# Who issues the last spectra: SyncE's transfers at the end of the forward transform shared out to GpSimd and ScalarE

## The chip, the cores and the metric

One Trainium2 chip, all 8 cores. Each core runs the same program on its own share: layer 0's forward transform is computed by every core over all images, everything behind it is for the core's own eight depth planes. The metric is the device time in microseconds of the slowest core, as a median over runs.

## What is computed

Input `x` is 64 x 64 x 64 positions with 32 channels. Four layers follow, each `x = x + layer(group_norm(x))`. Layer 0, the one in which the change lies, is a spectral convolution in three dimensions:

```python
X = jnp.fft.rfftn(x, s=(127, 127, 127), axes=(0, 1, 2), norm='ortho')
oc1 = jnp.einsum('dhwi,iodhw->dhwo', X[:m1, :m2, :m3, :], w1s)   # and three more corners
y = jnp.fft.irfftn(out_ft, s=(127, 127, 127), axes=(0, 1, 2), norm='ortho')[:64, :64, :64]
```

with 16 modes per axis and corner, and complex weights of 32 x 32 x 16 x 16 x 16 for each of the four corners. Layers 1 to 3 (splines per channel, a 3 x 3 convolution with signs, a spectral convolution in two dimensions) come later and are not touched.

## The kernel before

The kernel has three stages, each in a Block of its own in which every engine has a program (SyncE `sp`, ScalarE `act`, GpSimd `pool`, VectorE `dve`, TensorE `pe`). The engines meet at the end of a Block (it appears in the trace as line 269 for the first stage), so the next stage begins when the last of them is there.

**Forward stage** (`phase_forward`, line 263). The 64 depth planes are taken two at a time: 32 pairs, `NP`. For each pair SyncE loads 1 MB of `x`, VectorE takes the statistics (L445), ScalarE and GpSimd subtract the mean (L381, L406), TensorE transforms over height (L508), ScalarE evicts in three parts (L370, `keep_rows`), TensorE transforms over width (L519), and VectorE scales the result into one of four buffers `Z` (L434); `s_z` counts these. Every step of the engines' loops takes one pair, and pair n reaches `Z` in step n + 3.

The spectra must end in `L0.modes`, one SBUF tile with other partitions than `Z` has. Pairs 0 to 23 go through DRAM: `store` (L297) writes them to `spectra`, and `read_back` (L212) brings a quarter of the pairs back in four cuts of 512 KB; the twelve cuts stand at the steps in `READ_AT` (12 to 15, 20 to 23, 28 to 31). The last eight pairs (`MOVED = 8`) go straight from `Z` to `modes` by `move` (L309): for one pair and one sign four transfers of 32 KB, so eight for a pair. SyncE issues them all but the second sign of pairs 30 and 31, which ScalarE issues behind its loop.

In the same stage SyncE also loads the first weights: half products 0 to 4 in pieces of 512 KB at steps of its loop (`PIECE_AT`, and three places near the end for half 4), half 5 in four pieces after its loop, when the buffers of the normalised images are free. Its last act in the stage is `moved_in(sp, NP - 2)`: it waits until the transfers of pairs 24 to 29 have landed, because the buffers `Z` are given away at the end of the stage.

**Depth stage** (`phase_depth`, line 537). SyncE first loads half 6 in four pieces, then half u = 7 to 63, 2 MB each, into a ring of five buffers, each as soon as the product that used the buffer is done (`sp.wait_ge(s_mm, before + 1)`); for half 7 that is product 0. GpSimd and VectorE clear two tiles (L605, L657), wait in `all_in` for every transfer into `modes`, and copy one mode at a time to `B.t` (L610, L660). TensorE transforms over depth (L679), ScalarE and VectorE keep the operands (L618, L662, L666), TensorE multiplies with the weights (L698), VectorE takes out the wanted sums (L649, L654), and TensorE goes back over depth (L710).

The order on each queue is that of the program: an instruction that waits holds up all behind it on its engine.

Of the kernel before, what the change touches and what calls it, by code (L numbers as in the profile page):

```python
# [23 lines left out]
NP = D // PAIR  # L24
# [27 lines left out]
class Places:  # L52


    def __init__(self, nc, ctx, tag, side=None):
        self.nc, self.ctx, self.tag, self.side = nc, ctx, tag, side
# [129 lines left out]
class Layer0:  # L186
# [6 lines left out]
    ZBUFS, MOVED = 4, 8  # L193

    def __init__(self, nc, ctx, once, weights):
        pl = Places(nc, ctx, "L0")
        self.weights = weights

        self.modes = pl.sb("modes", [128, KW * 1024])
        self.modes_in, self.moved = pl.sem("modes_in"), [pl.sem(f"moved{p}") for p in range(self.ZBUFS)]  # L200
        self.w_buf = [pl.sb(f"w{p}", [128, 4096]) for p in range(self.RING)]

        right = Places(nc, once, "L0", side="right")
        self.once = [right.sb(f"once{p}", [128, 4096]) for p in range(self.FIRST - self.RING)]
        self.w_in = [pl.sem(f"w_in{p}") for p in range(self.FIRST)]
        self.fd, self.ed = pl.sb("fd", [128, 128]), pl.sb("ed", [128, 2, 128])
        self.diag = pl.sb("diag", [128, 8])
        self.tables_in = pl.sem("tables_in")
        self.z_out = [pl.sem(f"z_out{p}") for p in range(self.ZBUFS)]
        self.read = 0  # L210
# [23 lines left out]
    def moved_in(self, eng, pairs):  # L234

        for p in range(self.ZBUFS):
            ours = [n for n in range(NP - self.MOVED, pairs) if n % self.ZBUFS == p]
            eng.wait_ge(self.moved[p], 16 * 8 * len(ours))

    def place(self, half):  # L240

# [21 lines left out]
def phase_forward(nc, x, consts, spectra_dram, l0):  # L263
# [5 lines left out]
    with ExitStack() as ctx:  # L269
        pl = Places(nc, ctx, "A")  # L270
# [6 lines left out]
        ZBUFS = l0.ZBUFS  # L277
# [17 lines left out]
        READ_AT = {hi + 4 + cut: (hi - l0.QUARTER, hi, cut) for hi in (8, 16, 24) for cut in range(4)}  # L295

        def store(eng, n, signs):  # L297

            p, (quarter, at) = n % ZBUFS, divmod(n, l0.QUARTER)
            eng.wait_ge(s_z, 2 * (n + 1))  # L300
            for sign in signs:
                for ri in range(2):
                    lo = sign * 64 + ri * 32
                    dst = spectra_dram[quarter, ri, at * PAIR:(at + 1) * PAIR, :, sign]
                    eng.dma_start(dst.rearrange("d k f -> k d f"),
                                  Z[p][lo:lo + 32, :, sign:sign + M].rearrange("k d h a g -> k d (h a g)")
                                  ).then_inc(z_out[p], 16)

        def move(eng, n, sign):  # L309

            eng.wait_ge(s_z, 2 * (n + 1))
            for ri in range(2):
                lo = sign * 64 + ri * 32
                for d2 in range(PAIR):
                    row = l0.row_of(n * PAIR + d2, ri)
                    dst = l0.modes[row:row + 1, :].rearrange("o (k f) -> o k f", k=32)
                    eng.dma_start(dst[:, :, sign * 256:sign * 256 + 256],
                                  Z[n % ZBUFS][lo:lo + 32, d2, sign:sign + M].rearrange("k h a g -> k (h a g)")
                                  ).then_inc(l0.moved[n % ZBUFS], 16)

        @block.sync
        def _(sp):
            def load(s):
                sp.dma_start(X[s % BUFS], xv[s]).then_inc(x_in[s % BUFS], 16)

            load(0)
            sp.dma_start(st.avg[:], consts["avg"]).then_inc(st.avg_in, 16)
            load(1)
            for dst, name in ((fh, "fh0"), (fw, "fw0")):
                sp.dma_start(dst[:], consts[name]).then_inc(s_const, 16)  # L330
            load(2)
            for s in range(STEPS):
                if s + 3 < NP:
                    if s + 3 >= BUFS:
                        for e in s_xn.values():
                            sp.wait_ge(e, s + 3 - BUFS + 1)
                    load(s + 3)
                if s == 4:
                    for dst, name in ((l0.fd, "fd0"), (l0.ed, "ed0"), (l0.diag, "diag8")):
                        sp.dma_start(dst[:], consts[name]).then_inc(l0.tables_in, 16)  # L340
                if NP - 2 <= s <= NP:
                    for e in s_xn.values():
                        sp.wait_ge(e, NP - 3)
                    for piece in ((0,), (1,), (2, 3))[s - NP + 2]:
                        l0.load_piece(sp, l0.EARLY, piece)
                if 3 <= s < NP + 3 - l0.MOVED:
                    store(sp, s - 3, (0, 1))
                if s >= NP + 3 - l0.MOVED:
                    for sign in (0, 1) if s - 3 < NP - 2 else (0,):
                        move(sp, s - 3, sign)  # L350
                if s in PIECE_AT:
                    l0.load_piece(sp, *PIECE_AT[s])
                if s in READ_AT:
                    lo, hi, cut = READ_AT[s]
                    l0.read_back(sp, spectra_dram, lo, hi, cut, 4)
            for e in s_xn.values():
                sp.wait_ge(e, NP)
            for piece in range(l0.PIECES):
                l0.load_piece(sp, l0.RING, piece)
            l0.moved_in(sp, NP - 2)  # L360

        @block.scalar
        def _(act):
            def keep_rows(n, b):

                lo, hi = BANKS[b]
                act.wait_ge(s_h, len(BANKS) * n + b + 1)
                if b == 0 and n >= 2:
                    act.wait_ge(s_w, n - 1)
                act.activation(rows[n % 2][:, lo:hi].rearrange("p g r n -> p (g r n)"),  # L370
                               P_h[b][:, 0:(hi - lo) * 2 * PAIR * KHP], ACT.Copy).then_inc(s_rows, 1)

            for s in range(NP + 1):
                if s >= 1:
                    keep_rows(s - 1, 0)
                if s < NP:
                    act.wait_ge(st.s_mean, s + 1)
                    if s >= 2:
                        act.wait_ge(s_h, len(BANKS) * (s - 1))
                    for g in range(ON_ACT):  # L380
                        ins = act.activation(XN[s % 2][:, g * 128:g * 128 + 128].rearrange("p (c w) -> p c w", c=2),  # L381
                                             X[s % BUFS].rearrange("p (w g c) -> p g c w", g=G, c=2)[:, g],
                                             ACT.Identity, bias=st.minus_mean[s % 2][:, g:g + 1])
                    ins.then_inc(s_xn["act"], 1)
                if s >= 1:
                    keep_rows(s - 1, 1)
                    keep_rows(s - 1, 2)
            for n in (NP - 2, NP - 1):
                move(act, n, 1)

        @block.gpsimd
        def _(pool):
            def root(n):

                pool.wait_ge(st.s_turn, n + 1)
                if n >= 4:
                    pool.wait_ge(st.s_rstd, PAIR * (n - 3))
                pool.tensor_tensor(st.root[n % 4][:], st.turned[n % 2][:, 0:PAIR], st.mhalf[:], ALU.pow).then_inc(st.s_root, 1)

            pool.memset(st.mhalf[:], -0.5).then_inc(st.s_mh, 1)  # L400
            pool.wait_ge(st.s_mh, 1)
            for n in range(NP):
                pool.wait_ge(st.s_mean, n + 1)
                if n >= 2:
                    pool.wait_ge(s_h, len(BANKS) * (n - 1))
                pool.tensor_tensor(XN[n % 2][:, ON_ACT * 128:].rearrange("p (g c w) -> p g c w", c=2, w=W),  # L406
                                   X[n % BUFS].rearrange("p (w g c) -> p g c w", g=G, c=2)[:, ON_ACT:],
                                   st.minus_mean[n % 2][:, ON_ACT:].unsqueeze(2).unsqueeze(3)
                                   .broadcast_to([128, G - ON_ACT, 2, W]), ALU.add).then_inc(s_xn["pool"], 1)
                if n >= 1:  # L410
                    root(n - 1)
            root(NP - 1)

        @block.vector
        def _(dve):
# [1567 lines left out]
```

## Time and profile before

| | us |
|---|---|
| median of 3 runs | 911.93 |
| lowest, highest | 908.92, 919.97 |
| profiled execution | 906.97 |
| its span on the slowest core (3) | 905.0 |
| spans of all cores | 889.4 to 905.0 |

How to read it: the profiled execution is one run, and its span runs from the first to the last instruction of core 3; all rows below are from that core. Busy shares over the span are TensorE 74%, VectorE 65%, ScalarE 38%, GpSimd 20%; but the stages have different limits, so these averages say little. The forward stage takes the first 217 us, the depth stage lasts to about 610, and the later layers take the rest. Issuing a DMA takes time on the queue that issues it; it is not counted as busy, but stands in the order of time as "SPq", "ACTq", or on GpSimd as an instruction of its own.

### The profile page before, as it was taken

Reading aid. Unit: us, or ns where it says so; the run is one execution under the profiler, and the core shown is the slowest. Engines: PE = TensorE matmul, PEld = TensorE weight load, DVE = VectorE, ACT = ScalarE, POOL = GpSimd, SP = SyncE. Lnnn points to the kernel's source line nnn. Section 1 sums busy time; section 2 is a strip of 40 time slices with the busy share of each in tenths; the row PEclk is TensorE's granted clock in tenths of the full one; section 3 lists DMA queues with packets and bytes.
Section 4 is the critical chain, followed back from the end, with each engine's and each line's share of the span. In section 5 each row is a group of like instructions: output and inputs, shape, how many; then the busy total and the mean of one; then the engine's idle time right before and its main releaser. Section 6 shows DMA issues by size and latency. Waiting matters only on the chain. (4 is left out here: it accounts for less than half of the span.)

```text
span 905.0 us, 19014 instructions; the slowest of 8 cores (889.4 to 905.0 us)
## 1 busy us (share of the span) xinstructions
PE 672.2 (74%) x7530; PEld 467.1 (52%) x7530; DVE 586.4 (65%) x1621; ACT 344.9 (38%) x639; POOL 180.8 (20%) x174
## 2 busy tenths in 40 slices
PE   2999999992875556566565666555789999889777
PEld 2999999992543323333333333324434444456667
DVE  5799999962884436755755548543798687753313
ACT  2788877760311101111111100101487657752221
POOL 2455555541110000000000000000641223210000
PEclk9999999996987667877868876676899999998988
DMA  8688999978899999999999999934663617443443
GB/s 267 207 291 273 326 325 327 305 205 249 286 323 319 321 337 337 339 343 339 336 333 340 343 338 336 346 133 137 195 169 106 170 42 179 129 145 71 119 130 153
DMA packets 57671, 225.52 MB, mean 249 GB/s; under 512 B 19072, under 2 KB 37504, under 8 KB 43888
## 3 DMA queue, kind: packets, MB, share of 16 engines
q1 hardware_dynamic: 49792, 213.82, 73.7%
q0 software_dynamic: 2464, 6.23, 2.5%
q10 hardware_dynamic: 5328, 4.26, 1.6%
q8 instruction: 60, 0.98, 0.4%
q14 instruction: 27, 0.22, 0.1%
HBM read 189.24 MB, written 15.73 MB: 226 GB/s over the span
## 5 line engine op out<-in xcount | busy, mean ns | idle before, releaser
L698 PE MATMUL B_pm<-L_w,B_sz 128*32 128x256 f32 x1984 | 174.8, 514 | 134.3 <-DMA L_w<-in_L_conv_w 128.7
L698 PEld LDWEIGHTS B_pm<-L_w,B_sz 128*32 128x32 f32 x1984 | 78.6, 139 | 212.4 <-issue 103.2
L649 DVE TENSOR_TENSOR B_cross<-B_pm,L_diag 128x1024 f32<-128x1024 f32 x64 | 78.4, 1225 | 140.4 <-PE B_pm L698 139.1
L508 PE MATMUL A_ph<-A_fh,L_once 128*128 128x68 f32 x1024 | 128.7, 281 | 0.0
L508 PEld LDWEIGHTS A_ph<-A_fh,L_once 128*128 128x128 f32 x1024 | 126.5, 198 | 2.6
L618 ACT ACTIVATE B_sz<-B_pd 32x256 f32<-32x256 f32 x128 | 47.8, 374 | 206.2 <-PE B_pd L679 203.5
L654 DVE TENSOR_REDUCE B_r<-B_cross 128x128 f32<-128x1024 f32 x64 | 78.1, 1220 | 2.2
L610 POOL COPY B_t<-L_modes 128x512 f32<-128x512 f32 x30 | 17.5, 613 | 303.8 <-PE B_pd L679 303.8
L519 PE MATMUL A_pz<-A_rows,A_fw 128*128 128x272 f32 x256 | 67.5, 407 | 0.5 <-ACT A_rows L370 0.5
L1297 ACT ACTIVATE C_square<-C_wk,K_shut 128x2048 f32<-128x2048 f32 x32 | 63.1, 1995 | 7.3 <-DVE C_wk L1447 7.3
L618 ACT ACTIVATE B_y<-B_py 128x128 f32<-128x128 f32 x32 | 8.9, 277 | 141.6 <-PE B_py L710 141.3
L1679 PE MATMUL C_pu<-C_square,K_cb 128*32 128x512 f32 x384 | 53.0, 621 | 11.9 <-DVE C_ub L1460 11.9
L370 ACT ACTIVATE A_rows<-A_ph 128x340 f32<-128x340 f32 (+1 forms) x96 | 43.9, 468 | 44.3 <-PE A_ph L508 44.3
L666 DVE COPY B_sz<-B_pd 32x256 f32<-32x256 f32 x120 | 50.8, 423 | 5.0 <-PE B_pd L679 1.4
L1686 PE MATMUL C_pf<-C_square,K_ca 128*32 128x512 f32 x384 | 52.3, 612 | 0.0
L519 PEld LDWEIGHTS A_pz<-A_rows,A_fw 128*128 128x128 f32 x256 | 47.1, 194 | 8.8 <-ACT A_rows L370 0.7
L381 ACT ACTIVATE L_once<-L_once,A_minus_mean 128x128 f32<-128x128 f32 x112 | 46.7, 504 | 11.8 <-DVE A_minus_mean L476 11.8
L679 PE MATMUL B_pd<-L_fd,B_t 128*128 128x128 f32 x256 | 39.7, 318 | 14.7 <-DVE B_t L660 14.7
L445 DVE BATCH_NORM_STATS2 A_bn<-L_once 128x6 f32<-128x128 f32 x224 | 44.6, 278 | 8.9 <-DMA L_once<-in_x 8.9
L679 PEld LDWEIGHTS B_pd<-L_fd,B_t 128*128 128x128 f32 x256 | 36.6, 228 | 25.6 <-issue 25.6
L406 POOL TENSOR_TENSOR L_once<-L_once,A_minus_mean 128x1024 f32<-128x1024 f32 x14 | 35.0, 2502 | 45.3 <-DVE A_minus_mean L476 45.3
L1447 DVE TENSOR_SCALAR C_wk<-C_copies,K_low,K_high 128x2048 f32<-128x2048 f32 x32 | 43.7, 1395 | 0.0
(174 smaller groups left out, 1009.1 us busy)
## 6 DMA issues: line engine op xcount, KB each, us to landing
L_w<-in_L_conv_w SPq DMA_DIRECT2D x57, 2048.0 KB, 27.9
L_once<-in_x SPq DMA_DIRECT2D x14, 1024.0 KB, 10.1
L_w<-in_x SPq DMA_DIRECT2D x12, 1024.0 KB, 10.6
L_w<-in_L_conv_w SPq DMA_DIRECT2D x20, 512.0 KB, 7.3
A_x<-in_x SPq DMA_DIRECT2D x6, 1024.0 KB, 11.3
spectra<-A_z SPq DMA_DIRECT2D x96, 64.0 KB, 6.6
L_modes<-spectra SPq DMA_DIRECT2D x12, 512.0 KB, 7.8
C_copies<-C_xt SPq DMA_DIRECT2D x40, 128.0 KB, 4.1
```

Source lines behind the costliest of these rows:

```text
L381: ins = act.activation(XN[s % 2][:, g * 128:g * 128 + 128].rearrange("p (c w) -> p c w", c=2), X[s % BUFS].rearrange("p (w g c) -> p g c w ...
L508: ins = pe.matmul(P_h[b][:, (g - lo) * width:(g - lo + 1) * width], XN[n % 2][:, g * 128:g * 128 + 128], fh[:, :], start=True, stop=True)
L519: ins = pe.matmul(P_z[n % 2][half][:, 0:8 * PAIR * KHP], fw[:, ri, :], rows[n % 2][:, half * 8:half * 8 + 8, ri], start=(ri == 0), stop=(r ...
L618: return act.activation(dst, src, ACT.Copy)
L649: dve.tensor_tensor(cross[:], P_m[half][:, :].rearrange("p (n b) -> p n b", b=8), l0.diag[:].unsqueeze(1).broadcast_to([128, 128, 8]), ALU ...
L654: dve.tensor_reduce(R[t % 2][:, 2 * half:2 * half + 2].rearrange("p k s o -> p (k s o)"), cross[:], AX_X, ALU.add).then_inc(s_r, 1)
L666: operands(dve, lambda d, s: dve.tensor_copy(d, s), 1, t // 2 + 1)
L679: ins = pe.matmul(P_d[:, kg * 128:kg * 128 + 128], T[:, 4 * kg:4 * kg + 4].rearrange("p h c -> p (h c)"), l0.fd[:, :], start=True, stop=True)
L698: ins = pe.matmul(P_m[half][kg * 32:kg * 32 + 32, at:at + 256], SZ[kw % 2][:, 2 * half + k2, hh * 4 + kg, 2 * s:2 * s + 2] .rearrange("p r ...
L1297: act.activation(QK[n % 4], WK[n % 3], ACT.Square, bias=shut[:, n % KG:n % KG + 1]).then_inc(s_q, 1)
L1679: ins = pe.matmul(PU[w4 * C:w4 * C + C, :], CB[:, g], QK[n % 4][:, w4 * 512:w4 * 512 + 512], start=(g == 0), stop=(g == KG - 1), tile_posi ...
L1686: ins = pe.matmul(PF[w4 * C:w4 * C + C, :], CA[:, g], QK[n % 4][:, w4 * 512:w4 * 512 + 512], start=(g == 0), stop=(g == KG - 1), tile_posi ...
```

## The change

- SyncE no longer issues the transfers of pairs 29 (eight), 30 and 31 (first sign, four each). GpSimd issues them, after its last own work in the stage: pair 29 first, then pairs 30 and 31. ScalarE keeps the second sign of pairs 30 and 31.
- The four read-backs at steps 28 to 31 go from SyncE's to ScalarE's queue, each at the end of ScalarE's step.
- SyncE goes on to the pieces of weights at once.
- Two new semaphores count GpSimd's transfers; `moved_in` waits for them too: for pair 29's always, for those of pairs 30 and 31 only where all pairs are asked for.

```diff
     def moved_in(self, eng, pairs):
         for p in range(self.ZBUFS):
-            ours = [n for n in range(NP - self.MOVED, pairs) if n % self.ZBUFS == p]
-            eng.wait_ge(self.moved[p], 16 * 8 * len(ours))
+            ours = [n for n in range(NP - self.MOVED, min(pairs, NP - 3)) if n % self.ZBUFS == p]
+            more = [n for n in (NP - 2, NP - 1) if n < pairs and n % self.ZBUFS == p]
+            eng.wait_ge(self.moved[p], 16 * (8 * len(ours) + 4 * len(more)))
+        eng.wait_ge(self.moved_pool[0], 16 * 8)
+        if pairs > NP - 2:
+            eng.wait_ge(self.moved_pool[1], 16 * 4 * (pairs - (NP - 2)))
@@ SyncE's loop
                 if s >= NP + 3 - l0.MOVED:
-                    for sign in (0, 1) if s - 3 < NP - 2 else (0,):
-                        move(sp, s - 3, sign)
+                    for sign in (0, 1) if s - 3 < NP - 3 else ():
+                        move(sp, s - 3, sign, l0.moved[(s - 3) % ZBUFS])
                 if s in PIECE_AT:
                     l0.load_piece(sp, *PIECE_AT[s])
-                if s in READ_AT:
+                if s in READ_AT and s < NP - 4:
@@ ScalarE
                     keep_rows(s - 1, 1)
                     keep_rows(s - 1, 2)
+                if s in READ_AT and s >= NP - 4:
+                    lo, hi, cut = READ_AT[s]
+                    l0.read_back(act, spectra_dram, lo, hi, cut, 4)
             for n in (NP - 2, NP - 1):
-                move(act, n, 1)
+                move(act, n, 1, l0.moved[n % ZBUFS])
@@ GpSimd
             root(NP - 1)
+            for sign in range(2):
+                move(pool, NP - 3, sign, l0.moved_pool[0])
+            for n in (NP - 2, NP - 1):
+                move(pool, n, 0, l0.moved_pool[1])
```

## Rows read from the trace of the kernel before

**Rows 1.** Stretches: busy us (instructions) of PE, PEld, DVE, ACT, POOL; clock, DMA share, GB/s.
```profile
200.00:230.00 30.00, 12.75 (x83) 9.60 (x82) 8.69 (x18) 3.90 (x10) 2.96 (x3) 0.66 0.77 222
300.00:400.00 100.00, 59.10 (x577) 33.70 (x574) 57.75 (x91) 13.90 (x39) 4.68 (x8) 0.72 1.00 335
```

**Rows 2.** Waits from 229 to 610 us: who waited for whom, total, times, longest.
```profile
PE B_pm L698 <- DMA L_w<-in_L_conv_w: 128.7, 42, 6.7
SPq L252 <- PE B_pm L698: 301.7, 51, 12.9
```

**Rows 3.** Order of time, SyncE's queue: start us, us taken, what is issued.
```profile
195.19 4.91 SPq L317 DMA_DIRECT2D L_modes<-A_z  x8
200.26 1.57 SPq L219 DMA_DIRECT2D L_modes<-spectra  x1
201.93 1.14 SPq L255 DMA_DIRECT2D L_w<-in_L_conv_w  x2
203.12 10.61 SPq L317 DMA_DIRECT2D L_modes<-A_z  x16
213.83 5.60 SPq L255 DMA_DIRECT2D L_once<-in_L_conv_w  x8
229.51 4.26 SPq L252 DMA_DIRECT2D L_w<-in_L_conv_w  x2
```

**Rows 4.** Order of time, the other engines around the end of the stage.
```profile
195.00 1.11 DVE L434 TENSOR_TENSOR A_z<-A_pz,A_rstd 128x272 f32<-128x272 f32 x2 [2.23 <-PE A_pz L519]
196.72 0.85 ACT L370 ACTIVATE A_rows<-A_ph 128x340 f32<-128x340 f32 x2
...
197.82 0.69 POOL L398 TENSOR_TENSOR A_root<-A_turned,A_mhalf 128x2 f32<-128x2 f32 x1 [2.17 <-DVE A_turned L469]
...
198.69 0.51 ACT L370 ACTIVATE A_rows<-A_ph 128x408 f32<-128x408 f32 x1 [1.11 <-PE A_ph L508]
...
200.63 1.08 DVE L434 TENSOR_TENSOR A_z<-A_pz,A_rstd 128x272 f32<-128x272 f32 x2 [2.70 <-issue]
...
202.76 6.20 ACTq L317 DMA_DIRECT2D L_modes<-A_z  x8
...
205.45 1.06 DVE L434 TENSOR_TENSOR A_z<-A_pz,A_rstd 128x272 f32<-128x272 f32 x2 [3.33 <-PE A_pz L519]
...
217.09 1.80 POOL L605 MEMSET B_sz<- 128x2048 f32 x1 [18.58 <-POOLq L269]
217.59 1.76 DVE L657 MEMSET B_sz<- 128x2048 f32 x1 [11.07 <-PEq L269]
219.27 0.69 DVE L660 COPY B_t<-L_modes 128x512 f32<-128x512 f32 x2
...
220.11 3.75 PE L679 MATMUL B_pd<-L_fd,B_t 128*128 128x128 f32 x16 [14.75 <-DVE B_t L660]
...
244.86 3.66 PE L698 MATMUL B_pm<-L_once,B_sz 128*32 128x256 f32 x64
```

**Rows 5.** Stretches of 2 us, columns as in rows 1.
```profile
200.00:202.00 2.00, 2.00 (x19) 1.92 (x17) 1.26 (x4) 0.36 (x1) 0.00 (x0) 1.00 0.25 38
...
210.00:212.00 2.00, 0.00 (x0) 0.00 (x0) 0.00 (x0) 0.00 (x0) 0.00 (x0) 0.50 1.14 163
...
214.00:216.00 2.00, 0.00 (x0) 0.00 (x0) 0.00 (x0) 0.00 (x0) 0.00 (x0) 0.50 0.08 18
```

**Rows 6.** GpSimd's copies in the last stage: ns min/median/max; landing in us.
```profile
L1077 POOL DMA_DIRECT2D C_copies<-C_xt x47: 489/496/1412, 638.0 to 763.7; - x47
...
DMA to landing us min/median/max: 2.1/3.6/9.4
```

**Rows 7.** Line 317's issues on ScalarE (ns min/median/max), and landing of all its transfers.
```profile
L317 ACTq DMA_DIRECT2D L_modes<-A_z x8: 510/614/814, 202.8 to 208.4; - x8
...
DMA to landing us min/median/max: 3.4/6.5/8.7
```

**Rows 8.** DMA issues from 203.1 to 205.5 us: KB each, median us to landing.
```profile
L_modes<-A_z ACTq DMA_DIRECT2D x4, 32.0 KB, 8.3
```

More of the change, by code:

```diff
@@ L200, in __init__ @@
         self.modes_in, self.moved = pl.sem("modes_in"), [pl.sem(f"moved{p}") for p in range(self.ZBUFS)]
+        self.moved_pool = [pl.sem(f"moved_pool{e}") for e in range(2)]
         self.w_buf = [pl.sb(f"w{p}", [128, 4096]) for p in range(self.RING)]
@@ L307, in store, with move @@
                                   ).then_inc(z_out[p], 16)
-        def move(eng, n, sign):
+        def move(eng, n, sign, sem):
             eng.wait_ge(s_z, 2 * (n + 1))
@@ L318, in move @@
                                   Z[n % ZBUFS][lo:lo + 32, d2, sign:sign + M].rearrange("k h a g -> k (h a g)")
-                                  ).then_inc(l0.moved[n % ZBUFS], 16)
+                                  ).then_inc(sem, 16)
         @block.sync
```

## The prediction

> **What bounds the kernel now.** I read the stretches of the trace first, then the waits, then the order of time around the seam between the forward transform and the depth stage, because the change touches only that seam. The stretches show the depth stage at a DMA share of 1.00 and 335 GB/s [rows 1]: while the 57 loads of 2048 KB run, transfers are the limit, and one load costs 2.10 MB / 335 GB/s = 6.3 us. The waits say the same from both sides: TensorE waits 128.7 us for weights, and SyncE waits 301.7 us for TensorE to give a buffer back, which costs nothing as long as the transfers behind it are busy [rows 2]. So the depth stage ends when its loads end, and it begins, as far as loads go, with the one for half 7, which needs the first product (half 0) done; SyncE issues it at 229.51 [rows 3]. Whatever moves that instant moves the end of the kernel by the same amount, since nothing after it is touched. The seam has room: the mean share from 200 to 230 us is 0.77, and single stretches of 2 us stand at 0.25 and 0.08 [rows 1, 5].
>
> Now the order of time. The last spectra (pair 31) are ready at 205.45 + 1.06 = 206.5 [rows 4]. ScalarE's eight transfers are issued by 202.76 + 6.20 = 209.0 [rows 4]. SyncE is late: the read-back of 512 KB goes out at 200.26, two pieces of weights at 201.93, and only at 203.12 come the sixteen transfers of pairs 29 (8), 30 (4) and 31 (4), though pair 29 was ready at 196.1 and pair 30 at 201.7 [rows 3, 4]. They take 10.61 us, 0.66 each, to 213.73 [rows 3]. Then four pieces of half 5 (half of the 5.60 us of the row of eight, to 216.7), and the block can end: GpSimd starts its memset at 217.09, VectorE its own at 217.59; VectorE's copy follows at 219.27, at the memset's end, so the landing of the last transfers does not show; TensorE starts at 220.11 [rows 3, 4]. The seam is bound by what SyncE has to issue, not by bytes: a transfer of 32 KB takes about 0.2 us of all engines (32.8 kB / 163 GB/s in the stretch 210 to 212) and 0.66 us of SyncE [rows 3, 5].
>
> **The change part by part.**
> 1. *Sixteen issues leave SyncE* (10.61 us), and with them the last four read-backs (0.5 each, the last 1.57) [rows 3]. SyncE's pair 28 needs 4.91 us from about 193.3 (today 195.19, late by the earlier read-backs), so the two early pieces go out near 198.3 and the four pieces of half 5 from about 199.5 (their wait, ScalarE's and GpSimd's last normalised rows, ends at 196.8) to about 202.5. SyncE is then free 14 us sooner and stops being what ends the block.
> 2. *Read-backs on ScalarE.* Each stands after the step's last evictions. There ScalarE is idle: the pair of evictions ends at 196.72 + 0.85 = 197.57 and the next starts at 198.69, a gap of 1.11 [rows 4]. ScalarE's issue takes 0.51 to 0.81 [rows 7], so three cost nothing; the fourth, if it takes SyncE's 1.57, delays the eviction of pair 31 by 0.45 us, and all behind it. What they wait for are the stores of pair 23, issued in step 26, two steps ahead of the first such read-back; a step lasts 5.6 us (195.00 to 200.63 [rows 4]) and the nearest transfers land in 6.5 [rows 7], so I expect no wait. Price 0, bound 0.45. If this cover were gone at every step it would be under 2 us in all.
> 3. *Sixteen issues on GpSimd.* Its last own work ends at 197.82 + 0.69 = 198.5 [rows 4]. The nearest rows for the price are its copies of the last stage: 0.49 us at the least, 0.50 the median, and 1.41 at the most, which I take for the first after a pause [rows 6]. With these: pair 29 (8) takes 1.41 + 7 x 0.5 = 4.9, from 198.6 to 203.5; pair 30 (4) goes to 205.5, then pair 31 from 206.5: 1.41 + 3 x 0.5 = 2.9, to 209.4. Bounds for one issue are 0.49 and 1.41; I take the median, since such a copy takes a tile of 32 partitions like a transfer of spectra.
> 4. *The landing of the last of them.* Transfers of this line land 3.4 to 8.7 us after issue, median 6.5 [rows 7]; so 212.8 to 218.1, and by the median 215.9. The bytes give the same: SyncE now pushes 1 MB and 2 MB of weights at once next to the 0.5 MB read-back. That is 3.67 MB / 335 = 11.0 us, and 24 transfers of 32 KB are 0.79 MB / 163 = 4.8 us; 15.8 us from about 199, and an assumed microsecond to land, is 215.8. So the weights that start early also stand ahead of the spectra that everyone waits for.
> 5. *What ends the block.* SyncE now waits for pair 29 from GpSimd, landed at about 203.5 + 8.3 = 211.8, 8.3 being what ScalarE's transfers took when two pieces of weights stood ahead [rows 8]; ScalarE is done at 209.0, GpSimd at 209.4. Whether the block's end holds GpSimd until its own transfers have landed no row shows. The trace puts GpSimd's start after the seam down to its own queue at line 269, and not to another engine's [rows 4]; I therefore take that its end has a part of its own and does wait, and keep the other as a rival. Then the block ends at 215.8 + 0.4 (the same 0.4 as between SyncE's last issue, 216.7, and 217.09) = 216.2, against 217.1: **0.9 us sooner**. The memset (1.76), the copy, TensorE's transform and the first product follow as today, the clock too: it was down to 0.50 by 210 and TensorE still idles some 14 us [rows 4, 5].
> 6. *After that.* Half 6 is issued after the seam as today, and the first product from the buffers of halves 5 and 6 is at 244.86 [rows 4], 28 us later; it hides. Load 7 starts 0.9 us sooner, at 228.6. Bounds by the landing alone: 212.8 would give 217.09 - 213.2 = 3.9 sooner, 218.1 would give 1.4 later.
>
> The sum: the profiled execution took 906.97, so 906.1. The runs shown have 908.92, 911.93 and 919.97; with the profiled one the middle of the four is (908.92 + 911.93) / 2 = 910.4, which I take as the kernel's level rather than the median 911.93. Forecast: 910.4 - 0.9 = **909.5 us**.
>
> A rule stands against this change. The rows say that SyncE needs 0.66 us for a transfer which keeps the DMA engines for 0.2 [rows 3, 5], so in this stretch issue is the dearer side. The Trainium skill, "DMA: Bandwidth & Descriptors", section "Issuing engines are not separate DMA queues", says that transfers from several issuers share the same 16 engines and that only sequencer time is saved, "usually small relative to the DMA itself". By that rule alone the time would stay at 910.4; by the row there are up to 10.61 us of issue to save, of which the landing gives most back.
>
> **The rivals.**
> - *The block's end does not wait for GpSimd's landings.* Then it ends with pair 29, by about 212.5, the memset is done by 214.8 beside the transfers in flight, and the copy waits for 215.9 instead of 219.27: 3.4 sooner, 907.0. For it: VectorE has its own wait for all transfers behind the memset, which is the only one the data needs.
> - *Nothing gained: shared transfers.* Two queues more, but the spectra of pair 31 land behind 2 MB of weights, at 217 or later: 910.4 to 911. For it: ScalarE's transfers behind two pieces took 8.3 [rows 8], and now six pieces and a read-back stand there; it is also where the page named above would put the time; against it: the transfers of pair 31 are small, and the queues take turns.
> - *GpSimd's issue is the new bound (slower).* At 1.41 us each, the sixteen end at 198.6 + 22.6 = 221.2; with 3.6 to land [rows 6] and 0.4, the block ends at 225.2, 8 us later: 918.5. It decides from the price at which 198.6 + 16c + 3.6 + 0.4 = 217.1, c = 0.91 us. Against it: half of the 47 copies took under 0.50 [rows 6].
> - *The change doesn't do what it says* would be SyncE still late because its wait for the last normalised rows or for ring space holds it; then half 5 comes later, but it isn't needed until 244.86 [rows 4]: no change.
>
> **How the numbers follow.** Forecast (block waits for landings, landing near 215.8) 0.45; no wait 0.25; nothing gained 0.15; slower by GpSimd's price or by a landing past 218: 0.15. The seam alone: 4.5 us sooner at best (memset done at 214.8, landing before it) to 8 later. One execution and the next differ by more than any of these, 908.92 to 919.97, so I widen for the median: 902 to 916, which leaves out the far part of the slow rival and the upper runs. 2% is 18 us, about what a measurement of this kernel can tell from no change; no case reaches it except by a stall that I can't name: faster 0.01, same 0.96, slower 0.03.
>
> **What would show it.** Right: SyncE's pieces of half 5 near 200 to 203; GpSimd's issues from 198.6 in three groups with about 0.5 each; the seam's memsets at 216 to 217, TensorE's first transform near 219.2 and load 7 near 228.6; the depth stage at share 1.00. Rival one: memsets by 213 and a gap before VectorE's copy. Slower: GpSimd still issuing past 212. Wrong altogether: load 7 moved, but the end of the depth stage not moved with it, or ScalarE's evictions late before 198.

## The result

| | before | after |
|---|---|---|
| median of 11 runs each, us | 911.94 | 918.15 |
| ratio after / before, 95% interval | | 1.0065 (1.0043 to 1.0086) |
| profiled execution, us | 906.97 | 914.23 |
| mean of the 8 cores, from pair 31 ready to VectorE's copy `B_t` ("the seam"), us | 13.0 | 16.9 |
| mean start of load 7, us | 227.6 | 232.7 |

The change makes the kernel 0.65% slower, about 6 us. The forecast was 909.5 (902 to 916): the sign and the range are both missed. The medians are over all runs; the ratio, here and below, is of the fast runs alone, those in which no group of four cores ran at a lower granted clock. The seam is worked out from the order of time of each core: the end of the last `A_z` to the start of VectorE's `B_t`. Load 7 is the first load of 2048 KB in the depth stage. Of its 5.1 us of delay the seam is 3.9; pair 31 itself was ready 1.9 us later in this profile (206.9 against 205.0 on the mean of the cores), and as a kernel without any of the change reaches 206.6 (e12 below), that part isn't shown to be the change's.

The order of time after, SyncE's queue on core 2, the slowest (compare [rows 3]):

```profile
179.20 0.59 SPq L260 DMA_DIRECT2D L_w<-in_L_conv_w  x1
179.84 8.11 SPq L322 DMA_DIRECT2D L_modes<-A_z  x8
188.04 1.05 SPq L260 DMA_DIRECT2D L_w<-in_L_conv_w  x1
189.13 8.45 SPq L322 DMA_DIRECT2D L_modes<-A_z  x8
197.68 0.54 SPq L260 DMA_DIRECT2D L_w<-in_L_conv_w  x1
198.26 8.79 SPq L322 DMA_DIRECT2D L_modes<-A_z  x8
207.15 1.18 SPq L260 DMA_DIRECT2D L_w<-in_L_conv_w  x2
208.42 20.05 SPq L260 DMA_DIRECT2D L_once<-in_L_conv_w  x8
237.03 6.84 SPq L257 DMA_DIRECT2D L_w<-in_L_conv_w  x3
```

Groups of eight spectra take 8.1 to 8.8 us where 4.9 was read before. GpSimd on the same core (compare [rows 4]):

```profile
201.72 6.05 POOL L322 DMA_DIRECT2D L_modes<-A_z  x12
210.07 1.96 POOL L322 DMA_DIRECT2D L_modes<-A_z  x4 [2.30 <-DVE A_z L446]
225.85 1.80 POOL L617 MEMSET B_sz<- 128x2048 f32 x1 [13.82 <-POOLq L274]
```

GpSimd issues fast (6.05 / 12 = 0.50 us each) and is done at 212.0, and then the stage doesn't end for 13.8 us. The DMA issues from 211 to 214 us tell why (KB each, median us to landing; compare [rows 8]):

```profile
L_modes<-A_z ACTq DMA_DIRECT2D x3, 32.0 KB, 13.8
L_modes<-A_z POOLq DMA_DIRECT2D x3, 32.0 KB, 12.0
```

The last spectra, 32 KB each, land 12 to 14 us after issue. The stretches on core 3, after (compare [rows 5]; the columns are those of rows 1):

```profile
208.00:212.00 4.00, 0.00 (x0) 0.00 (x0) 0.00 (x0) 0.00 (x0) 1.66 (x4) 0.79 1.19 210
212.00:216.00 4.00, 0.00 (x0) 0.00 (x0) 0.00 (x0) 0.00 (x0) 0.00 (x0) 0.50 1.16 189
216.00:220.00 4.00, 0.00 (x0) 0.00 (x0) 0.00 (x0) 0.00 (x0) 0.00 (x0) 0.50 0.76 178
...
232.00:236.00 4.00, 3.53 (x46) 2.79 (x47) 3.58 (x7) 1.62 (x5) 0.00 (x0) 1.00 0.31 57
```

The hole of 214 to 216 (share 0.08, [rows 5]) is gone, but what fills it moves only 178 to 210 GB/s. The hole ahead of load 7 (234.5 on this core), when halves 5 and 6 are in and no buffer is free, is not new. The kernel before has it as well, ahead of its load 7 at 229.51:

```profile
228.00:232.00 4.00, 4.00 (x44) 2.69 (x40) 2.44 (x2) 0.43 (x2) 0.43 (x1) 0.81 0.20 68
```

### The profile page after: what moved, and what is told of

It reads as the page before. It is cut to its first block and busy times, and to the rows that moved or that the text cites. A ratio compares the mean times of both kernels' runs of the same rounds, so it can differ in the third digit from the quotient of the medians.

```text
span 912.4 us, 19016 instructions; the slowest of 8 cores (894.2 to 912.4 us)
## 1 busy us (share of the span) xinstructions
PE 673.9 (74%) x7530; PEld 468.4 (51%) x7530; DVE 586.1 (64%) x1621; ACT 345.4 (38%) x639; POOL 188.3 (21%) x190
## 5 line engine op out<-in xcount | busy, mean ns | idle before, releaser
L520 PE MATMUL A_ph<-A_fh,L_once 128*128 128x68 f32 x1024 | 130.6, 283 | 0.0
L520 PEld LDWEIGHTS A_ph<-A_fh,L_once 128*128 128x128 f32 x1024 | 128.6, 201 | 2.7
L691 PEld LDWEIGHTS B_pd<-L_fd,B_t 128*128 128x128 f32 x256 | 36.9, 230 | 31.2 <-issue 31.2
```

The lines of the kernel that those rows point to most:

```text
L520: ins = pe.matmul(P_h[b][:, (g - lo) * width:(g - lo + 1) * width], XN[n % 2][:, g * 128:g * 128 + 128], fh[:, :], start=True, stop=True)
L691: ins = pe.matmul(P_d[:, kg * 128:kg * 128 + 128], T[:, 4 * kg:4 * kg + 4].rearrange("p h c -> p (h c)"), l0.fd[:, :], start=True, stop=True)
```

## The experiments

Each was timed in five rounds against the kernel before. Means are over the 8 cores of one profile. "Landing" is from the end of the last issue to the last landing of the spectra; MB is what a core moved from 170 to 300 us, from the GB/s of its stretches. Pair 31 is ready at 204.7 to 206.9 on these means, in whatever kernel; so the seam, counted from there, is surer than a time counted from the start of the span. The letters (W, R, D, G, T, F, B, Q) name the theories as the expectations state them.

| kernel | seam | landing | MB | ratio (95%) |
|---|---|---|---|---|
| before | 13.0 | 3.2 | 36.3 | 1 |
| after | 16.9 | 12.9 | 35.3 | 1.0065 (1.0043 to 1.0086) |
| e1, after, no wait of GpSimd at the end | 16.1 | 13.2 | 35.1 | 1.0013 (0.9995 to 1.0031) |
| e2, after, half 5 late | 15.3 | 9.8 | 35.4 | 1.0016 (1.0003 to 1.0029) |
| e3, before, read-backs on ScalarE | 17.7 | 5.1 | 34.7 | 1.0066 (1.0041 to 1.0091) |
| e4, only spectra shared | 17.9 | 13.9 | 34.9 | 1.0052 (1.0034 to 1.0070) |
| e5, e4 and half 5 late | 12.8 | 5.6 | 35.7 | 1.0006 (0.9988 to 1.0023) |
| e7, before, half 5 late | 12.0 | 3.1 | 36.3 | 0.9988 (0.9968 to 1.0008) |
| e8, e5, no end wait, weights after landings | 10.7 | 5.9 | 36.0 | 1.0008 (0.9990 to 1.0026) |
| e9, e8 and half 4 late | 8.8 | 4.0 | 35.4 | 1.0021 (1.0001 to 1.0040) |
| e10, after, pieces cut by columns | 16.3 | 10.9 | 35.7 | 1.0019 (1.0001 to 1.0038) |
| e11, e4, cut by columns, no end wait | 16.1 | 13.2 | 35.6 | 1.0031 (1.0005 to 1.0057) |
| e12, before, cut by columns | 12.1 | 3.6 | 36.9 | 0.9964 (0.9944 to 0.9984) |
| e13, before, weights first in one queue | 16.8 | 5.4 | 34.9 | 1.0026 (1.0008 to 1.0045) |
| e14, e4, two of half 5's pieces late | 15.9 | 10.9 | 35.6 | 1.0027 (1.0004 to 1.0050) |
| e15, e12 and half 5 late | 12.4 | 3.9 | 36.7 | 0.9990 (0.9970 to 1.0011) |

**Is it the end of the stage?** e1:

```diff
-        block = ctx.enter_context(nc.Block())
+        block = ctx.enter_context(nc.Block(no_gpsimd_drain=True))   # forward stage only
```

> The changed kernel, but the forward stage's Block ends without GpSimd's drain (GpSimd's own transfers needn't have landed for the stage to end; VectorE and GpSimd still wait for all of them before they read). Measure: the time from the start of the last A_z (pair 31) to VectorE's copy B_t; 13.8 us before, 18 to 19.6 after on six cores. Theory W (the last spectra land late, behind SyncE's pieces of weights): the memset moves up by 5 us or more, then the copy waits for the landings, so the seam shortens by at most the memset, 1.8 us, to 17 or so; time 1.003 to 1.006 of before. Rival D (the stage's end waits for GpSimd's queue, which is the whole loss): the seam falls to 14 or less, and the time to that of before or under it.

The order of time on core 3 of this run:

```profile
203.89 1.96 POOL L322 DMA_DIRECT2D L_modes<-A_z  x4 [2.30 <-DVE A_z L446]
207.84 1.80 POOL L617 MEMSET B_sz<- 128x2048 f32 x1 [1.99 <-POOLq L274]
```
```profile
208.33 1.76 DVE L669 MEMSET B_sz<- 128x2048 f32 x1 [4.73 <-PEq L274]
219.77 0.76 DVE L672 COPY B_t<-L_modes 128x512 f32<-128x512 f32 x2 [9.67 <-DMA L_modes<-A_z]
```

On this core GpSimd's memset starts 2.0 us after its last issue (1.7 to 6.9 over the eight cores) instead of 14.1 (8.6 to 14.1), and well before its last landing: so the end of a Block does hold GpSimd until its own transfers have landed. In the changed kernel and in e2, e4, e5, e10 and e14 VectorE's memset starts 1.4 to 1.5 us after GpSimd's last landing, and GpSimd's own 0.9 to 1.0, on every one of the 48 cores. But in e1 the copy then waits 9.67 us for the same transfers. The mean seam shrinks by 0.8 us only, so by the seam the end wait is a small part and the landing the large one. Load 7 comes 2.6 us later than before, 0.3% of the time, which lies within the interval of the ratio.

The time says more than the seam: 1.0013 against 1.0065 is most of the loss, and W's 1.003 to 1.006 is missed. In e1's profile load 7 is 2.5 us sooner than in the changed kernel's, and 2.2 us of that is pair 31, ready sooner. How much of the 6 us is the end wait is therefore not settled.

**The weights ahead.** e2 leaves the read-backs where the change put them:

```diff
@@ SyncE, forward stage
-            for piece in range(l0.PIECES):
-                l0.load_piece(sp, l0.RING, piece)
@@ SyncE, head of the depth stage
+            for half in (l0.RING, l0.RING + 1):      # half 5, then half 6
```

> The changed kernel, but SyncE issues the four pieces of half 5 at the head of the depth stage, before those of half 6, and so nothing of half 5 ahead of the last spectra. Theory W: the last transfers land 4 to 6 us after issue and no longer 10 to 14; the memsets start 7 to 9 us after pair 31 is ready, the seam is 11 to 13 us against 18 to 19.6, and the time 1 to 2 us under before (ratio 0.998). Rival D (the end of the stage costs what it costs whatever is in the queues): seam unchanged at 18 or more, ratio 1.006. Rival R (ScalarE's read-backs make SyncE late): seam shortens by at most 3 us, ratio 1.003.

Between the two: landing 9.8 instead of 12.9, seam 15.3. Neither the 11 to 13 of the weights alone nor the 18 of rival D. The nearest is rival R, the seam shorter by at most 3 us (it is 1.7). So a second thing is at work.

**The two halves of the change apart.** e3 is the kernel before with `read_back(act, ...)` at steps 28 to 31; e4 is the changed kernel with `if s in READ_AT:` back on SyncE.

> The kernel before with one part of the change: the four late read-backs on ScalarE's queue; all spectra as before. Rival R: SyncE's groups of eight transfers beside them take 8 to 9 us and no longer 5, SyncE's last transfer goes out 3 to 6 us later, and the seam is 16 to 19 us; ratio 1.004 to 1.006. Theory W: the groups may be slower, but the seam stays near 14 and the ratio within 0.002 of 1.

> The changed kernel with the four late read-backs back on SyncE: only the spectra are shared. Theory W: SyncE's pieces of half 5 stand ahead of the last spectra as in the changed kernel, seam 17 to 19 us, ratio 1.004 to 1.006. Rival R: groups of eight back to 5 us, seam 14 or less, ratio 1.000 or under.

Each half alone costs nearly the whole loss. e3, SyncE's queue on core 3:

```profile
179.54 6.16 SPq L317 DMA_DIRECT2D L_modes<-A_z  x8
185.80 0.54 SPq L255 DMA_DIRECT2D L_w<-in_L_conv_w  x1
186.38 9.90 SPq L317 DMA_DIRECT2D L_modes<-A_z  x8
196.38 0.53 SPq L255 DMA_DIRECT2D L_w<-in_L_conv_w  x1
196.95 6.62 SPq L317 DMA_DIRECT2D L_modes<-A_z  x8
203.66 1.15 SPq L255 DMA_DIRECT2D L_w<-in_L_conv_w  x2
204.86 10.27 SPq L317 DMA_DIRECT2D L_modes<-A_z  x16
```

SyncE had four fewer read-backs to issue and was later for it: its last spectra are out at 215.1 (213.7 in [rows 3]), and they land 8 us later than that. On the mean of the cores they are out at 215.4 instead of 212.5, though pair 31 was ready no later. In the changed kernel one issue of SyncE's takes up to 2.4 us at such a place:

```profile
L322 SPq DMA_DIRECT2D L_modes<-A_z x10: 590/591/2379, 178.6 to 189.1; - x10
```

(core 2, 179 to 190 us; ns min/median/max). One such issue proves little, as the kernel before has some too (up to 1.9 us). The count does: from 178 us until pair 31 is ready, six to seven of SyncE's issues of spectra take over 1 us, on the mean of the cores, in each of the five kernels with the late read-backs on ScalarE (the changed one, e1, e2, e3, e10), and about two (1.4 to 2.2) in each of the other eleven. What goes beyond 0.6 us in an issue adds up to 7.1 to 8.3 us a core against 1.4 to 2.1. ScalarE's own issue of a read-back takes 0.46 to 0.59. So the cost isn't on the engine that got the read-backs but on the one that lost them. Here rival R holds, and W's expectation for e3 is refuted.

e4 has SyncE back at 4.9 and 6.2 us for its last groups of eight on core 3, and the seam is 17.9 all the same. Its stretches on that core:

```profile
204.00:208.00 4.00, 0.22 (x1) 0.00 (x0) 1.06 (x2) 0.00 (x0) 1.96 (x4) 0.91 1.05 292
208.00:212.00 4.00, 0.00 (x0) 0.00 (x0) 0.00 (x0) 0.00 (x0) 0.00 (x0) 0.50 1.05 239
212.00:216.00 4.00, 0.00 (x0) 0.00 (x0) 0.00 (x0) 0.00 (x0) 0.00 (x0) 0.50 1.10 260
216.00:220.00 4.00, 0.00 (x0) 0.00 (x0) 0.00 (x0) 0.00 (x0) 0.00 (x0) 0.50 0.81 193
```

The share is at 1.05 to 1.10 from 204 to 216 us, and the rate falls from 292 to 239 once pair 31's transfers are in the queues too. W's expectation for e4 came true, R's not: each of the two is enough alone, and together they cost hardly more. Over the eight cores, e4 moves 233 GB/s from 2 to 6 us behind pair 31 and 243 from 6 to 10, at a share of 1.02 in both.

**Both taken away, then more.** e5 is e4 with e2's edit.

> The changed kernel with both suspects taken away: the four late read-backs are SyncE's again, and half 5's pieces are issued at the head of the depth stage. Theory W plus R (the last spectra are late because of what is queued beside them: pieces of weights, and read-backs that hold up SyncE, each enough alone): the last transfers land 5 to 7 us after issue, the stage ends about 1.4 us after GpSimd's, the seam is 10 to 12 us against 13.0 on the mean of the cores before, ratio 0.996 to 0.999. Rival G (GpSimd's queue lands later than the others in any case): GpSimd's landings stay 10 us or more behind their issue, seam 15 or more, ratio 1.002 or over.

Landing 5.6, as W plus R said, and so rival G (GpSimd's queue is slow in itself) falls. But the seam is 12.8, not 10 to 12, and the ratio 1.0006: with both faults gone the sharing gains nothing.

e7 moves half 5 alone in the kernel before:

> The kernel before, with one thing moved: half 5's four pieces at the head of the depth stage. None of the change is in it. SyncE ends its part 2.9 us sooner. Theory W: the last spectra land as before (216.6 on core 3, 3.4 us after issue), and the seam shortens by 1.5 to 2.5 us, to 10.5 to 11.5; ratio 0.997 to 0.998. Rival (the seam is set by the landings): the seam shortens by less than 1 us, ratio 0.999 to 1.001.

Seam 12.0, a microsecond less, load 7 at 226.9 (227.6 before), ratio 0.9988, not told apart from 1. W's 1.5 to 2.5 us less and 0.997 to 0.998 are missed; the rival, that the landings set the seam, is the nearer. e8 adds e1's edit to e5 and `l0.moved_in(sp, NP)` at the head of SyncE's depth part; e9 moves the last two pieces of half 4 behind that wait as well.

> As the run with both undone, and the stage ends without GpSimd's drain, and at the head of the depth stage SyncE waits until all spectra have landed before it issues halves 5 and 6. Theory W plus R, with the drain as a third part: the memset lies beside the landings, VectorE's copy follows the last landing at once, seam 7 to 9 us, 4 to 6 less than before; ratio 0.993 to 0.996. Rival (landings, not drain and memset, are all that counts): seam as in the run with both undone, 10 to 12; ratio 0.997 to 0.999.

> As the run before it, and the last two pieces of half 4 too wait for the landings. Theory W: these 1 MB stand ahead of the last spectra as well, so the landings come 1 to 3 us sooner, seam 5 to 8; ratio 0.991 to 0.995. Rival (by then nothing but the transfers' own time counts): no difference from the run before it. If half 4 then comes too late, TensorE waits for weights near product 4 and load 8 to 11 come later, and the ratio is worse than that of the run before it although its seam is shorter.

These are the most telling, and both expectations missed: the seams of 7 to 9 and 5 to 8 us by a little, the ratios of 0.993 to 0.996 and 0.991 to 0.995 altogether. The seam is 2.3 and 4.2 us shorter than before, and the time isn't: 1.0008 and 1.0021. On core 0, the stretches before, then in e8:

```profile
200.00:210.00 10.00, 2.10 (x8) 1.43 (x8) 1.06 (x2) 0.34 (x1) 0.00 (x0) 0.78 0.85 226
210.00:220.00 10.00, 2.73 (x13) 2.77 (x14) 2.37 (x3) 0.00 (x0) 1.80 (x1) 0.50 0.81 297
220.00:230.00 10.00, 8.04 (x85) 5.26 (x88) 6.77 (x13) 4.48 (x12) 2.33 (x4) 0.70 0.70 207
```
```profile
200.00:210.00 10.00, 5.86 (x35) 4.76 (x33) 2.45 (x6) 1.14 (x3) 7.50 (x16) 1.00 0.91 217
210.00:220.00 10.00, 2.30 (x11) 2.33 (x12) 2.53 (x3) 0.00 (x0) 1.80 (x1) 0.54 0.60 116
220.00:230.00 10.00, 8.04 (x111) 5.88 (x114) 7.91 (x15) 5.60 (x15) 2.33 (x4) 0.95 1.00 333
```

226 + 297 + 207 = 730 against 217 + 116 + 333 = 666, times 10 us: 0.64 MB less by 230, worth 1.9 us at 335 GB/s. On the mean of the cores e8's load 7 starts 1.3 us sooner than before, and from there to the last product it needs 375.4 us instead of 372.8. The time saved at the seam had been paid with weights that now stand behind it. Over all rows of the table the time goes with the MB better than with the seam: every kernel at 35.6 or less has a ratio over 1.001, and the only one faster beyond its interval has the most. It is a tendency and not a law (e1 has fewer MB than the changed kernel and a better time). e9 has 0.9 MB less than before. Up to 300 us TensorE waits for weights 18.7 us in e9 and 14.7 in e8 (means of the cores), as its expectation feared for half 4, but the loads behind load 7 come about 3 us sooner in e9 and not later.

**Does the size of the packets matter?** The DMA queues of e4, core 3, 208 to 212 us, then 212 to 216:

```profile
q1 hardware_dynamic: 74, 0.82, 90.1%
q0 software_dynamic: 78, 0.08, 8.6%
q10 hardware_dynamic: 76, 0.05, 6.4%
...
q1 hardware_dynamic: 80, 0.92, 96.6%
q0 software_dynamic: 75, 0.07, 7.4%
q10 hardware_dynamic: 75, 0.05, 5.7%
```

SyncE's, GpSimd's and ScalarE's queues (q1, q0, q10; packets, MB, share) have nearly the same number of packets, though q1's moved 0.82 MB and the others' 0.08 and 0.05. The Trainium skill, "DMA: Bandwidth & Descriptors", section "Queues, rings and completion order", says that each engine goes round the queues packet by packet; these counts agree. The shares say where the time goes: the packets of q1 took 90.1% of the engines' time and moved 0.82 MB, which is 228 GB/s of the time they took, against 335 GB/s at a share of 1.00 in [rows 1]; the small ones took 15% together. So the loss in rate is mainly that the packets of weights took longer, whether they moved slowly or waited.

e10 is the changed kernel and e12 the kernel before with

```diff
     def load_piece(self, eng, half, piece):
+        if half >= self.EARLY:
+            cols = slice(piece * 1024, piece * 1024 + 1024)
+            eng.dma_start(self.weights_of(half)[:, cols], self.weights[half][:, cols]
+                          ).then_inc(self.w_in[self.place(half)[0]], 16)
+            return
```

> The changed kernel, but the pieces of halves 4, 5 and 6 are cut by columns and not by rows: the same 512 KB each, as rows of 4 KB and no longer of 16 KB. In the trace of the run that only shares the spectra, SyncE's, GpSimd's and ScalarE's queues finish nearly the same number of packets between 208 and 216 us on core 3 (74 and 80, 78 and 75, 76 and 75 in 4 us each), so each 1 KB packet of spectra waits for one of 16 KB of weights. Theory T (the queues take turns by the packet): with 4 KB the turn is shorter, the last spectra land 6 to 8 us after issue against 10 to 14.8, the seam falls from 16.9 on the mean of the cores to 12 to 14, and the ratio from 1.0065 to 0.999 to 1.003. Rival F (the spectra wait for all bytes queued earlier, in whatever packets): landings and seam as in the changed kernel, ratio 1.005 to 1.008.

> The kernel before with the same cut by columns, as the control: nearly all of these pieces stand in one queue with the spectra. Both theories: ratio 0.998 to 1.002 and a seam of 12 to 14 us, as before. If rows of 4 KB move more slowly, the ratio is over 1.002 and the run above has that in it too.

> The shared spectra with the read-backs on SyncE, pieces of halves 4 to 6 as rows of 4 KB, and the forward stage ended without GpSimd's drain; half 5 ahead of the stage's end as in the changed kernel. Theory T: seam 9 to 12 us, nothing taken from the transfers, load 7 2 to 4 us sooner than before, ratio 0.995 to 0.998. Rival F: last landings 12 to 15 us after issue, seam 16 as in the run without the drain, ratio 1.001 to 1.004.

e10 lands in 10.9 (12.9), its seam is 16.3: turns of a quarter of the size should have given far more. But the turns weren't a quarter of the size. Core 3 of e10, its queues from 208 to 212 us, then its stretches:

```profile
q1 hardware_dynamic: 213, 0.76, 91.9%
q10 hardware_dynamic: 73, 0.05, 6.9%
q0 software_dynamic: 55, 0.06, 5.3%
```
```profile
208.00:212.00 4.00, 0.00 (x0) 0.00 (x0) 0.00 (x0) 0.00 (x0) 0.00 (x0) 0.50 1.04 218
212.00:216.00 4.00, 0.00 (x0) 0.00 (x0) 0.00 (x0) 0.00 (x0) 0.00 (x0) 0.50 1.04 148
```

With rows of 4 KB the queue of weights gets three to four packets through for one of the others', and moves 0.76 MB beside them where e4 moved 0.82. (On the mean of the cores, from 6 to 10 us behind pair 31: 155, 66 and 74 packets on q1, q0 and q10 in e10, and 80 on each in e4.) So the one-to-one count of e4 is no rule. Nor did the cut bring the weights that go through for one small packet down to a quarter: on this core 0.82 MB / 154 = 5.3 KB in e4 and 0.76 MB / 128 = 5.9 KB in e10, over the cores 5.3 and 4.1. e10 therefore doesn't test what shorter turns would give. What it shows is that this cut is no remedy. e11, meant to be the best of both, has a seam of 16.1 and is slower than before: what theory T forecast fails there too. e12, the control, came out faster than before, outside what both theories gave.

**One queue or three?** e13 is the kernel before; only the order in SyncE's queue differs: half 5's four pieces stand ahead of the transfers of pairs 29 to 31. e14 is e4 with half 5's pieces 2 and 3 at the head of the depth stage.

> The kernel before, all of its spectra on the queues they had, but SyncE issues half 5's four pieces ahead of the transfers of pairs 29 to 31 and not behind them. Nothing is shared, SyncE has as many issues as before. Theory B (the bytes of weights issued earlier are what the spectra wait for, in whatever queue): SyncE's last transfer goes out at about 214 to 216, lands 6 us or more later at 219 to 221, seam 15 to 18 us against 13.0 before, ratio 1.003 to 1.007. Rival Q (it takes several queues that alternate): in one queue the weights move at full speed, 320 GB/s or more from 204 to 212, the spectra land 3 to 4 us after issue as before, seam 13 to 14, ratio 1.000 to 1.002.

> Only the spectra are shared (read-backs on SyncE), and two of half 5's pieces go out early, two at the head of the depth stage. With none early the seam was 12.8 us on the mean of the cores, with four 17.9. Theory B: 15 to 15.8, the middle, and a ratio of 1.002 to 1.004. Rival: a step, either near 13 or near 18, because one queue in motion is enough to hold up the spectra.

> None of the change: the kernel before, the pieces of halves 4 to 6 cut by columns (rows of 4 KB), and half 5 issued at the head of the depth stage. If the two add up: 0.9964 x 0.9988 = 0.995, between 0.993 and 0.998. Rival: the depth stage is bound by its transfers and half 5 issued late only moves bytes behind the seam: ratio as with the cut alone, 0.996 to 0.999, though the seam is a microsecond shorter.

Core 3 of e13:

```profile
208.43 10.63 SPq L317 DMA_DIRECT2D L_modes<-A_z  x16
```
```profile
208.00:212.00 4.00, 1.38 (x7) 0.79 (x5) 1.07 (x2) 0.00 (x0) 0.00 (x0) 1.00 1.03 334
212.00:216.00 4.00, 0.00 (x0) 0.00 (x0) 0.00 (x0) 0.00 (x0) 0.00 (x0) 0.75 0.93 287
```

Both theories get half. The transfers issued there from 208 to 212 take 9.5 us, as B says: the spectra do wait for the bytes ahead of them in one queue as well. But the weights move at 334 GB/s at share 1.03, where e4 with three queues had 239 at 1.05, as Q says, and the last landing is 5.4 us behind its issue, not 13.9. The ratio, 1.0026, lies between the two forecasts. Counted from pair 31 and against the kernel before, SyncE's issues end 2.7 us later, with four pieces in front of them, and the landing takes 2.2 us more. Of these 4.9 us the seam shows 3.8, as the copy comes 1.1 us after the landing and not 2.3. e14 lies in the middle (0, 2, 4 pieces: seam 12.8, 15.9, 17.9), so the loss grows with the bytes in front. e15 doesn't add e7's gain to e12's; with the same cut in it, at 0.999, it also leaves e12's 0.9964 less sure than its own interval says.

## Why the prediction was wrong

The numbers are those of the prediction's parts.

1. *Sixteen issues leave SyncE: holds; what it gains doesn't.* The pieces of half 5 were due from 199.5. They went out at 208.4 (core 2) and 205.5 (core 1), since most of the groups of eight before them took 7 to 9.2 us instead of 4.91.
2. *Read-backs on ScalarE, price 0 with a bound of 0.45: this step failed.* ScalarE's side was right (0.46 to 0.59 an issue, within the gap of 1.11). The price and its bound covered only the queue that gets the work. e3 shows 1.0066 for this part alone, and the stall is on SyncE.
3. *GpSimd's price: right.* 0.50 each, 12 in 6.05 us, so the slow rival that hung on 1.41 each fails. That its 918.5 stands beside the measured median of 918.15 is luck.
4. *Landing 6.5 after issue, 215.9: this step failed, and is the largest.* It was 12.9 on the mean of the cores. The working had the weights ahead in it, but at 335 GB/s and with the spectra at 163: as if the two took turns at full speed. Together they moved 178 to 210. The same rule with the measured rate is not far off: 3.67 + 0.79 = 4.46 MB at about 200 GB/s are 22 us, from 199 to 221; the last landing was at 222.4 and the copy at 223.8 on the mean. The 6.5 us of [rows 7] had been measured with fewer weights in the queues.
5. *The block's end waits for GpSimd's landings: right*, against the rival without a wait. GpSimd's memset is 0.9 to 1.0 us behind the landing, where 0.4 was taken.
6. *"Whatever moves load 7 moves the end by the same amount": right for the change, where load 7 is 5.1 us later and the time about 6, and wrong as a rule.* In e8 load 7 is 1.3 sooner and nothing is gained. The depth stage ends when its bytes are through; what was loaded before load 7 counts as much as when load 7 starts. So the seam shorter by 4.5 us, held possible at best, would not have brought 4.5 us of time: e9's is shorter by 4.2 and brings none.

The forecast set a rule against its own rows: the Trainium skill, "DMA: Bandwidth & Descriptors", section "Issuing engines are not separate DMA queues", says that issuing from several engines "will only save the time on the sequencer it takes to initiate the DMA". e5 agrees: with both faults gone the sharing gains nothing that can be measured (1.0006). The loss of the whole change comes on top, from the weights issued earlier and from the read-backs. The rival "nothing gained: shared transfers" named the right place, "at 217 or later", but its time ended at 911. The forecast of no change beyond 2% holds.

**Why the rate falls stays open.** Shown: it falls with weights beside small transfers in three queues (e4, e10, the changed kernel) and not where the weights go ahead of the small ones in one queue (e13), and the cut by columns doesn't help. Small transfers by themselves were slow before the change too: 163 GB/s at a share of 1.14, from two queues [rows 5]. The changes that could tell were not run: spectra spread over more than one destination partition a transfer, and the same transfers on ScalarE's queue alone; so GpSimd's queue, the number of queues, and the 32 KB into one partition aren't told apart. Nor is it settled why SyncE's issues stall when the read-backs are on ScalarE's queue; only that they do.

## What to carry to other kernels

A stage end that waits for small transfers wants nothing large queued before or beside them: issuing the large ones "at once" gave the small ones 13.9 us of landing (e4) instead of 3.2. Price a moved transfer on every queue that stays, not on the one it moves to. And where the stage behind the seam is bound by bytes, count the bytes moved by some later time, not only the length of the seam: two kernels here shortened it by 2.3 and 4.2 us for nothing.

## What was not expected of the hardware

- A busy share of 1.0 isn't full speed: three queues with small and large transfers had it at 148 to 260 GB/s (core 3 of e10 and e4), one queue with the weights first at 334 (core 3 of e13).
- Queues that stand side by side had equal counts of packets when the weights came in rows of 16 KB (80, 80, 80 in e4), and unequal ones with rows of 4 KB (155, 66, 74 in e10; all from 6 to 10 us behind pair 31, means of the cores).
- With four read-backs of 512 KB on ScalarE's queue, six to seven of SyncE's small issues a core took over 1 us (up to 2379 ns against a median of 591 in the row shown), and about two without.
- The end of a Block waits for GpSimd's own transfers; VectorE's next instruction starts 1.4 to 1.5 us behind the last of their landings.
- Rows of 4 KB instead of 16 KB for the pieces of halves 4 to 6 made the kernel before faster once (0.9964, 0.9944 to 0.9984), but not together with half 5 late (0.9990).
